# Nine matmuls on zeros around the transposition of head 0's maximum in a fused FFN, attention and FFN kernel

**Trace summary.** How to read it: one execution, slowest core, us unless ns; L and a number is a source line. 1 busy time by engine, 2 the same in 40 slices (tenths; PEclk the granted TensorE clock), 3 DMA queues, 4 the chain that set the end, 5 groups by cost and what they waited for, 6 DMA issues and landing times.

```text
span 165.2 us, 3131 instructions; the slowest of 8 cores (162.0 to 165.2 us)
## 1 busy us (share of the span) xinstructions
PE 153.5 (93%) x1056; PEld 129.4 (78%) x1059; DVE 112.0 (68%) x345; ACT 60.9 (37%) x142; POOL 74.0 (45%) x96
## 2 busy tenths in 40 slices
PE   7799998899589899999899999999999999998991
PEld 2257796457379598998899999999999999988570
DVE  1672796995845656787959898968766776635532
ACT  3046178145133034342653523455414352335020
POOL 5444747177546503658798309499443000000200
PEclk9999999999965699999999999999999999999999
DMA  3899951144695500798486974453893000000001
GB/s 63 259 262 360 281 174 33 31 96 102 149 212 132 119 2 0 160 204 205 98 180 136 207 165 98 125 108 67 177 205 64 6 0 0 4 0 0 0 0 33
DMA packets 12100, 18.66 MB, mean 113 GB/s; under 512 B 2363, under 2 KB 7334, under 8 KB 12085
## 3 DMA queue, kind: packets, MB, share of 16 engines
q1 hardware_dynamic: 12085, 18.47, 46.3%
HBM read 8.12 MB, written 1.89 MB: 61 GB/s over the span
## 4 chain that ended last, share of the span: by engine, by line
PE 81%; DVE 9%; POOL 3%; DMA 3%; issue 2%; ACT 1%; SPq 0%; DVEq 0%
PE PS L1139 21%; PE PS L1078 13%; PE PS L1053 9%; PE PS L1102 8%; PE PS L1156 6%; PE PS L956 5%; PE PS L1118 3%; DMA X<-in_x 3%; PE PS L993 2%; DVE rt L817 2%; PE PS L1089 2%; PE PS L950 1%; DVE early L832 1%; PE PS L1124 1%; PE PS L980 1%
## 5 line engine op out<-in xcount | busy, mean ns | idle before, releaser
L1139 PE MATMUL PS<-early,XN 128*128 128x264 f32 (+7 forms) x256 | 45.6, 312 | 0.0
L832 DVE TENSOR_TENSOR early<-PS,early 128x231 f32<-128x231 f32 (+6 forms) x112 | 32.8, 293 | 14.3 <-PE PS L1089 8.5
L1139 PEld LDWEIGHTS PS<-early,XN 128*128 128x128 f32 x256 | 37.4, 191 | 1.9
L655 ACT ACTIVATE early<-PS 128x496 f32<-128x496 f32 (+1 forms) x48 | 20.6, 502 | 21.3 <-PE PS L1102 21.1
L643 ACT ACTIVATE early<-PS 128x264 f32<-128x264 f32 x16 | 6.3, 391 | 41.0 <-PE PS L1089 41.0
L1078 PE MATMUL PS<-QS,KS 128*128 128x264 f32 (+3 forms) x96 | 19.6, 304 | 0.0
L1102 PE MATMUL PS<-QB,KB 67*128 67x232 f32 (+15 forms) x128 | 17.5, 278 | 0.7 <-DVE QB L847 0.7
L956 PE MATMUL PS<-filler 128*128 128x512 bf16 x59 | 16.7, 424 | 1.3 <-POOL filler L437 1.1
L817 DVE SCALAR_TENSOR_TENSOR rt<-PS,b_all,rope_k 128x512 f32<-128x512 f32 x24 | 16.7, 742 | 1.5 <-PE PS L1053 1.5
L1102 PEld LDWEIGHTS PS<-QB,KB 67*128 67x128 f32 (+1 forms) x128 | 16.0, 194 | 1.3 <-DVE QB L847 0.7
L1053 PE MATMUL PS<-xs,ws 128*128 128x512 f32 x48 | 15.4, 436 | 0.5 <-issue 0.5
(11 more groups left out here) (119 smaller groups left out, 231.0 us busy)
## 6 DMA issues: line engine op xcount, KB each, us to landing
KS<-parts_k SPq DMA_DIRECT2D x48, 128.0 KB, 2.4
rope_k<-in_rope_k SPq DMA_DIRECT2D x2, 1024.0 KB, 12.3
q_scratch<-parts_q SPq DMA_DIRECT2D x12, 132.0 KB, 2.4
QS<-q_scratch SPq DMA_DIRECT2D x6, 264.0 KB, 4.0
rt<-in_w SPq DMA_DIRECT2D x4, 256.0 KB, 7.0
KS<-rt SPq DMA_DIRECT2D x16, 64.0 KB, 2.0
KS<-rt SPq DMA_DIRECT2D x8, 128.0 KB, 2.4
QB<-q_scratch SPq DMA_DIRECT2D x3, 264.0 KB, 4.7
```

The lines of the kernel that those rows point to most:

```text
L655: act.activation(PT[:, h % 2, PART_START[part]:PART_START[part] + n], PS[:, bank_of(h, part), 0:n], ACT.Exp).then_inc(exps_ready, 1)
L832: dve.tensor_tensor(place, PS[:, bank_of(h, part), start:start + cols_of(b)], place, ALU.max).then_inc(max_steps, 1)
L1139: done = pe.matmul(PS[:, Y_BANK, b * PITCH:NQ], XN[:, b, :], PT[:, h % 2, col:col + cols_of(b)], start=(b == 0), stop=(b == PARTS[2][-1][0]))
```

**Starting point.**

- Median of 3 runs: 167.93 us (167.78 to 167.94)
- Profiled execution, its time: 167.27 us
- Its span on the slowest core (core 0): 165.2 us
- Spans of cores 0 to 7: 165.2, 162.0, 163.1, 163.5, 163.9, 163.7, 164.1, 163.7 us
- Mean granted TensorE clock of cores 0 to 7: 0.969, 0.989, 0.966, 0.972, 0.976, 0.986, 0.975, 0.975
- Busy on core 0: PE, DVE, POOL, ACT: 93%, 68%, 45%, 37%
- Share of the chain that ended last, core 0: PE 81%, DVE 9%, POOL 3%, DMA 3%
- Transfers of KS<-rt (128 KB), issue to landing: 2.4 us

**Reference program.**

```python
x = x + 0.5 * ffn(layernorm(x))     # sigmoid(xr @ W_r) * (relu(xk @ W_k)**2 @ W_v), xr and xk mix a token with the one before
x = x + attn(layernorm(x))          # 16 heads of 64, rotary tables, causal softmax(q k / 8) v, then wo
x = x + 0.5 * ffn(layernorm(x))
```

**Change tried.** Three calls of `keep_busy` are added, with 5, 2 and 2 matmuls on zeros. Nothing is removed, and no other engine's list changes.

```diff
@@ -1180,9 +1180,12 @@
             keep_busy(3, ZERO_BANK)
             first_scores(0, 1)
             first_scores(0, 2)
+            keep_busy(5, ZERO_BANK)
             transpose_max(0)
             project(1, 2, 0)
+            keep_busy(2, ZERO_BANK)
             max_rows(0)
+            keep_busy(2, ZERO_BANK)
             for h in range(H):
                 second_scores(h)
                 if h == 0:
```

**After the run.** New time over old: 0.9848, so faster.

The changed kernel takes 165.48 us in the median of four runs (164.55 to 166.0), against 167.94 us (167.78 to 168.04) for the kernel before. The ratio is 0.9848, with a 95% interval of 0.9803 to 0.9893, so it is faster, by 1.1% to 2.0%. The profiled execution took 164.55 us, 2.72 us under the profiled one of before.

What follows compares the result with a forecast made beforehand. TensorE was taken as the bound, at half clock for 10.2 us on core 0. Holding the clock cuts the slowest span from 165.2 to 162.3 us; plus 2.07 gives 164.4, or 165.1 by the runs' distance; 164.7 taken, range 163.9 to 166.6.

Steps and rivals of the forecast that it cites:

- What the device time holds beside it: Time around the slowest core's span, taken as 2.07 us and added to 162.3 us for 164.4 us.
- The cause of the fall: At head 0's maximum, 2.32 us of idle TensorE before the clock falls to 1.2 GHz, for 10.2 us on core 0.
- The forecast's rival: Clock falls all the same at head 0, from 3-row matmuls or transposes; fill hidden and useless: 167.9 us, chance 0.09.
- The rule on long idle gaps: Skill rule cited for that rival: three short waits at head 0 would not lower the clock; filling them brings 0.
- The nine cost nothing: At head 0, nine matmuls of 0.22 us each hide in waits of 1.24, 0.56 and 0.52 us: cost 0.
- All three groups: Around head 0's maximum, groups of five, two and two cost 1.10, 0.44 and 0.44 us, all hidden.
- 6.74 us from second scores to `max_rows(1)`: This stretch at full clock takes 6.74 us on every core; core 0 gains 4.56 us, core 4 1.61.
- From `max_rows(1)` on everything moves up together.: Behind `max_rows(1)` the gain carries to the end; no fall in the clock from 56.8 us on.
- The rival of a fall that is left on some cores: Clock holds on most cores, one still falls once at head 0: 166.0 to 166.6 us, chance 0.11.
- The slowest span, 162.3 us: Core 4 becomes slowest after gaining 1.61 us, so the slowest span falls from 165.2 to 162.3 us, by 2.9.

Runs made afterwards that it cites:

- the three sets: The follow-up kernels were measured in three groups, each with its own runs of the kernel before: 167.09, 167.64 and 169.21 us.
- The run with 3-row matmuls: Changed kernel with 3 filler rows instead of 128 in its nine added matmuls: 167.77 us, ratio 1.0008 to the kernel before.
- the doubled run: Changed kernel with 10, 4 and 4 matmuls on zeros instead of 5, 2 and 2: 166.27 us, ratio 0.9941 to the kernel before.
- only the four: Changed kernel without the five matmuls ahead of `transpose_max(0)`, keeping both groups of two: 164.38 us, ratio 0.9849 to the kernel before.
- ones: Changed kernel with the filler tile set to 1.0 instead of 0.0: 167.26 us, ratio 0.9867 to the kernel before.
- only the five: Changed kernel with only the five matmuls ahead of `transpose_max(0)`, both groups of two left out: 167.13 us, ratio 1.0011 to the kernel before.
- 15 instead of 12 at the start: Changed kernel with four more matmuls ahead of `max_rows(1)` and 15 instead of 12 in the program's first group: 163.76 us, ratio 0.9823 to the kernel before.
- without the five: Changed kernel with 15 at the start and four ahead of `max_rows(1)`, less the five ahead of `transpose_max(0)`: 166.11 us, ratio 0.9819 to the kernel before.
- the pair behind `max_rows(0)`: Changed kernel with only the two matmuls behind `max_rows(0)`, the other seven left out: 168.43 us, ratio 0.9868 to the kernel before.

**Why the prediction was right, and the step that failed.**

The sign, the cause and the place of the gain came out as forecast, and the measured 165.48 us is 0.8 us over the predicted 164.7. The slowest span of the four runs is 162.3 to 163.1 us, near the 162.3 that was forecast. What the device time holds beside it was taken at 2.07 us and is 2.25 to 2.98 in these runs, where before has 1.87 to 2.13 in the 37 runs of the three sets that its ratios take. That term is what was sized too low, and why it grew no run shows. By its steps:

- *The cause of the fall.* Right in that full matmuls around the waits keep the clock up: 8 of 8 cores fell at head 0 before, and none of 24 in three profiled executions of the changed kernel. But the forecast told it as idle time, "2.32 us idle". The run with 3-row matmuls shows that filling the idle time is not it. The forecast's rival had it half right: the fall goes with few rows, and the zeros aren't useless against it because they have 128.
- *The rule on long idle gaps*, from the Trainium skill, "TensorE: Matmul & The Clock Gate", section "Why this matters for your kernels". Read as the rival read it, filling three short waits would have changed nothing, and the ratio is 0.9848. With 3-row matmuls next to no gap was left, 3.92 of 4.00 us busy, and the clock fell on all eight cores, so at head 0 the traces don't bear it out as enough. The early fall goes with it: there the waits were 1.86 us and more.
- *The nine cost nothing.* Right: 2.53 us from L1118 to L1102 against 2.54. The cover was larger than the 0.34 us that the waits leave, 0.76 us by the doubled run. That DVE waits next on the matmul behind each group was wrong for the five: transposes 0.76 us later moved the reduction by 0.11.
- *All three groups.* The forecast priced each and asked of none what it brings alone. The five are not needed: without them the gain is whole. Alone they keep some cores from falling and leave the slowest where it was, 1.0011.
- *6.74 us from second scores to `max_rows(1)`.* It is 6.93. The chain of work on core 0 of after, start, duration, piece:

```profile
46.86 1.03 PE PS L1078 x4
...
47.96 0.40 ACT early L643
...
48.45 0.41 DVE early L832
...
48.95 0.38 DVE early L832
...
52.10 0.56 DVE neg_max L837
```

  The four matmuls of part 0 take 1.03 us from the second scores on, not the 0.84 taken from the earlier trace rows. DVE is at part 1's maxima 3.18 us behind the second scores (48.95 - 45.77), where 3.00 were worked out, and the rest is 3.75 us against 3.74. So the undersized term is mainly TensorE's four matmuls, by 0.19 us; the steps between the engines are 0.18 us instead of 0.1, and what had been rounded up takes part of both back. The part that is DVE's was exact.
- *"From `max_rows(1)` on everything moves up together."* This is the step that failed. The forecast read 1.00 from 56.8 us on in before and took it to hold for the changed kernel. Four of eight cores fell there in the first execution, one in the second, none in the third, each for 1.6 us. The rival of a fall that is left on some cores had the right size and the wrong place. That the number still came out near is in part luck, by the next point.
- *The slowest span, 162.3 us.* The number was hit, for another reason. It was to be core 4, late by its start. It was late in before because of an earlier stretch, at 0.81 from 21.9 us and at 0.50 from 24.7 to 28.1, like five other cores with such a stretch at 0.81. In the profiled execution of after no core has one, though the change doesn't touch that stage. So core 4 reached its second scores at 44.90 us instead of 47.12, fell at head 1 and ended at 161.4. Of the 2.72 us between the two profiled executions, what comes from this chance and what from the change can't be told apart. The ratios of the sets, 0.987 in the first and 0.9878 in the third, are from several runs of each kernel and hang on it less. Cores 2 and 5 ended at 162.3, with a late fall of 1.6 us. Without one they would have stood at 160.7.

That the fall at head 1 comes from the same kind of stretch is shown by counts and not by one pair: where head 0 was held with all four and head 1 was not filled (the changed kernel three times, only the four, double, ones), 14 of 48 cores fell there; with four matmuls ahead of `max_rows(1)`, none of 24. A fall at head 0 doesn't rule it out: three cores fell at both, core 6 with only the five and cores 4 and 5 with the 3-row matmuls. Why some cores fall there and others don't with the same instructions at the same time, as cores 0 and 2 of after, no run here tells apart. Nor is it shown that 15 instead of 12 at the start does anything: eight of 96 cores against none of 16 can be chance.

The best version measured is the changed kernel with a fourth group ahead of `max_rows(1)` and 15 at the start: 0.9823 with the five, 0.9819 without them. It beats the kernel before for certain. Against the changed kernel it has 0.9 us in the medians of the third set, without the five, and the fourth group alone has 0.5 in the first; the intervals overlap (0.9771 to 0.9867 and 0.9816 to 0.994, 0.9795 to 0.9899 and 0.9836 to 0.9904), so this is not proven by the times.

**What to carry to other kernels.**

Where the clock strip dips while TensorE is busy, look at what it ran just ahead, in full-row work and not in busy time alone. Transposes, small matmuls and waits next to each other are one stretch, and a few matmuls of 128 rows in its waits, each group shorter than the wait, can keep the clock up at no cost. They have to stand early enough: once the clock is down, they cost double and don't bring it back at once. Then read the strip again on all cores and over several executions, since the next weak stretch may stand behind the one that was filled, and the slowest core is another one each time.

**What the runs showed of the hardware that was not expected.**

- With TensorE busy for 3.92 of 4.00 us on core 0, much of it in matmuls of 3 rows, the clock fell to 1.2 GHz, and so it did on all eight cores. With 128 rows in the same matmuls, and 1.24 us for five instead of 1.25, none fell.
- A matmul on zeros doubles its own price when the clock is down: eight took 3.35 us at 0.50, some 0.42 each, against 0.215 from start to start at 1.00. So a group that was to keep the clock up stands on the path once it is down.
- A third level, 0.81, held from 20 to 22 us on for 3 to 15 us. Six of eight cores had it in three executions (before, without the five, the pair behind `max_rows(0)`), four in two (the third one of the changed kernel, ones for zeros), none in the nine others. It came in a stage where TensorE is busy throughout (2.70 of 2.70 us in the windows above) and which the change doesn't touch, and it didn't come again from 42 to 150 us with TensorE busy for 105.47 of 108.00 us.
- At the start of the program the cores that fell are the eight with the longest waits of 112, 1.86 us and more, and the next longest is 1.74.
